# Graph stage: zero-row products that close each chunk, transposes in another order; other work placement at the passage and at the end

**Trace summary.** One profiled execution on the slowest core, in us unless ns is written; L12 is line 12 of the kernel. 1 busy time (PEld: TensorE's weight loads), 2 busy tenths in 40 slices (PEclk: granted clock), 3 DMA queues, 4 the chain that ended last, 5 costly groups with the idle time before them and its releaser, 6 DMA issues.

```text
span 1529.4 us, 19892 instructions
## 1 busy us (share of the span) xinstructions
PE 1317.4 (86%) x5892; PEld 862.7 (56%) x5892; DVE 907.7 (59%) x1472; ACT 616.4 (40%) x1066; POOL 903.5 (59%) x568
## 2 busy tenths in 40 slices
PE   6997799889888830898999999999999999999974
PEld 3645576667666620564565556555565655556532
DVE  3541666577667631456576667667575765766644
ACT  0221323342443222244455545446445544455451
POOL 2002654675477343145578778669588677787793
PEclk9999999999899965798999999999999999999977
DMA  9545222433352145324234343244253243433310
GB/s 299 192 166 140 94 88 87 174 126 138 138 196 93 60 165 220 116 67 114 63 93 128 89 128 101 71 128 119 63 143 105 67 135 94 115 108 90 105 42 28
DMA packets 108787, 179.35 MB, mean 117 GB/s; under 512 B 42913, under 2 KB 52449, under 8 KB 103441
## 3 DMA queue, kind: packets, MB, share of 16 engines
q1 hardware_dynamic: 96576, 143.93, 30.9%
q10 hardware_dynamic: 12112, 34.24, 7.4%
HBM read 81.06 MB, written 46.17 MB: 83 GB/s over the span
## 4 chain that ended last, share of the span: by engine, by line
PE 20%; POOL 17%; DVE 9%; issue 8%; ACT 3%; DMA 2%; SPq 1%; ACTq 1%; POOLq 0%; DVEq 0%
POOL acc L1058 8%; PE a_bank L1480 4%; PE a_bank L1443 4%; DVE rden L1331 4%; POOL acc L1053 3%; PE a_bank L1456 3%; PE a_bank L67 2%; PE a_bank L68 2%; PE a_bank L69 2%; DVE mx L1313 2%; PE a_bank L1491 2%; POOL h L1082 2%; POOL tn L1081 2%; ACT pt L1205 1%; DMA pt<-in_wp_t 1%
## 5 line engine op out<-in xcount | busy, mean ns | idle before, releaser
L1313 DVE TENSOR_REDUCE mx<-a_bank 128x1 f32<-128x512 f32 x512 | 341.4, 673 | 271.8 <-PE a_bank L1456 270.3
L1205 ACT ACTIVATE pt<-a_bank 128x512 f32<-128x512 f32 x512 | 302.0, 597 | 378.7 <-PE a_bank L1443 360.3
L1058 POOL TENSOR_TENSOR acc<-acc,pt 128x1024 f32<-128x1024 f32 x128 | 305.0, 2383 | 18.3 <-ACT pt L1205 9.7
L1443 PE MATMUL a_bank<-sq_stack,sk_stack 98*128 98x512 f32 x512 | 227.0, 446 | 31.9 <-DMA sq_stack<-sht 15.4
L1456 PE MATMUL a_bank<-sk_stack,sq_stack 96*128 96x512 f32 x512 | 219.6, 432 | 20.2 <-DVE mx L1313 19.8
L1053 POOL TENSOR_TENSOR acc<-pt 128x1024 f32<-128x1024 f32 x64 | 152.8, 2387 | 117.6 <-PE a_bank L1491 78.7
L1443 PEld LDWEIGHTS a_bank<-sq_stack,sk_stack 98*128 98x128 f32 x512 | 98.2, 192 | 158.5 <-issue 95.6
L811 PE MATMUL g_bank<-m,sf 128*128 128x320 f32 x512 | 147.5, 432 | 1.9 <-issue 1.9
L1456 PEld LDWEIGHTS a_bank<-sk_stack,sq_stack 96*128 96x128 f32 x512 | 99.6, 195 | 67.5 <-DVE mx L1313 54.5
L1331 DVE RECIPROCAL rden<-a_bank 128x128 f32<-128x128 f32 x128 | 119.8, 940 | 21.5 <-PE a_bank L1491 21.5
L67 PE MATMUL a_bank<-hh,wqkh 128*128 128x512 f32 x256 | 103.9, 406 | 30.1 <-DVE wqkl L1401 30.0
(11 more groups left out here) (166 smaller groups left out, 2498.1 us busy)
## 6 DMA issues: line engine op xcount, KB each, us to landing
sq_stack<-qh SPq DMA_DIRECT2D x256, 64.0 KB, 2.0
sk_stack<-kh SPq DMA_DIRECT2D x256, 64.0 KB, 2.1
m_rows<-mout SPq DMA_DIRECT2D x8, 1280.0 KB, 5.0
m<-m_rows SPq DMA_DIRECT2D x8, 1280.0 KB, 5.7
xraw<-in_x_t SPq DMA_DIRECT2D x8, 1024.0 KB, 7.6
xn<-in_x SPq DMA_DIRECT2D x8, 1024.0 KB, 7.4
h_rows<-xn ACTq DMA_DIRECT2D x8, 1024.0 KB, 3.9
t_rows<-houth SPq DMA_DIRECT2D x8, 1024.0 KB, 7.9
```

What stands on the lines that cost most here:

```text
L1058: nc.gpsimd.tensor_tensor(acc[:, two, :], acc[:, two, :], pt[:, step + 1, two, :], ALU.add).then_inc(s["sum_done"], 1)
L1205: nc.scalar.activation(pt[:, i, 2 * half + k, :], bank[:, k, :], ACT.Exp).then_inc(s["exp_done"], 1)
L1313: nc.vector.reduce_max(mx[:, half, k, n:n + 1], bank[:, 2 + e % 2, :], AX).then_inc(s["emax_done"], 1)
L1443: nc.tensor.matmul(bank[:, k, :], sk[0:3 * DH + 2, c % 2, j, i * P:(i + 1) * P], sq[0:3 * DH + 2, c % 2, j, :], start=True, stop=True).the ...
```

**Timings so far.**

- median of three timed runs: 1535.47 us (1534.55 to 1535.77)
- the profiled execution: 1531.31 us, span 1529.4 us
- busy in the span: TensorE 1317.4 us (86%), VectorE 907.7 (59%), GpSimd 903.5 (59%), ScalarE 616.4 (40%)
- TensorE's busy tenths in 40 slices: 6997799889888830898999999999999999999974
- its granted clock in tenths: 9999999999899965798999999999999999999977

**Task.**

```python
# layer 0, per batch: graph attention to the first 20 rows, 16 heads, two directions
q_exp = where(v.sum(-1) == 0, 0, q)            # a zero row gets no condition
self_feat = concat([v, q_exp]) @ W_self.T + b_self
output = self_feat
for d in range(2):
    A = (adj if d == 0 else adj.swapaxes(1, 2))[:, :, :20, :]
    aff = where(A.sum(-1) > 0, qh @ kh.T / sqrt(32), NEG) + (A @ w_bias + b_bias)
    output += (softmax(aff) @ kv) @ Wout[d] + bout[d]
x = v + relu(output)
# layer 1, per batch: self-attention between two conditioned layer norms, 16 heads
h = sln(x, w)                                  # gamma(w) * layernorm(x) + beta(w)
q, k, val = split(h @ Wqkv.T + bqkv)
out = (softmax(q @ k.T) / sqrt(512)) @ val
h1 = out @ Wp.T + bp + x
y = sln(h1, w) + h1
```

**Modification.** In the prologue `vparts` uses the storage of `wself_raw`. In the graph stage the zero-row products of three chunks follow the third chunk's products, with the wait for `z` ahead of them, and the fourth chunk's stands alone; the banks are named in another order. TensorE transposes the first two weight tiles, each behind one eviction, and the older normalised rows behind them. ScalarE converts the second weight tile ahead of the older rows. The first two matrices of layer 1 are loaded in steps 1 and 2 of the graph stage, into the storage of `v`. The last rows of the graph stage are scaled, split and given their bias by VectorE, ScalarE and GpSimd together. The layer-1 weights are split by quarters. In the last batch's last two chunks TensorE sums the keys with products by ones in place of GpSimd; the output products of the last batch for three of four feature chunks are done in its last chunk; and what is left goes by 128 columns. The diff, cut to its core (the other `key_sum` calls of `batch` get the same `final` condition):

```diff
-        SFB = (0, 6, 7, 1)
+        SFB = (6, 7, 0, 1)
...
+                if isinstance(b, int) and b < 3:
+                    sp.dma_start(t["v"][:, b - 1], d["wqkv_t"][:, b - 1, :].rearrange("(c p) o -> p c o", p=P)
+                                 ).then_inc(t["w_in"][b - 1], 16)
...
-            lo_rows(B - 1)
-            for i in range(NT):
-                add_bp(B - 1, i)
+            for f in (0, 2):
+                pool.wait_ge(s["hh_done"], 4 * (B - 1) + f + 1)
+                nc.gpsimd.tensor_tensor(houtl[:, f, :], hout[:, f, :], houth[:, f, :].bitcast(F32),
+                                        ALU.subtract).then_inc(s["hl_done"], 1)
...
                 self_features(b, par)
                 for i in range(TILES):
                     hi_weights(b - 1, i)
-                    if i < FC:
-                        if not (isinstance(b, int) and b == 1):
-                            scale_ln(b - 2, i)
-                        if not last:
-                            hi_chunk(b + 1, i)
+                    if i >= 1 and not (isinstance(b, int) and b == 1):
+                        scale_ln(b - 2, i - 1)
+                    if i < FC and not last:
+                        hi_chunk(b + 1, i)
...
             for i in range(TILES):
                 hi_weights(B - 1, i)
-                if i < FC:
-                    scale_ln(B - 2, i)
-                    hi_rows(B - 2, i)
+                if i >= 1:
+                    scale_ln(B - 2, i - 1)
+                    hi_rows(B - 2, i - 1)
             normalise(B - 1)
+            act.wait_ge(s["t_stored"], 32 * (B - 1))
             for f in range(FC):
-                scale_ln(B - 1, f)
-                hi_rows(B - 1, f)
+                act.wait_ge(s["ho_done"], f + 1)
+                nc.scalar.activation(houth[:, f, :], hout[:, f, :], ACT.Copy).then_inc(s["hh_done"], 1)
             store_h(B - 1)
...
+                    if i == NT + 1 and has_next:
+                        nonzero_rows(b + 1)
...
+            dve.wait_ge(s["gb_in"], 16 * 2 * FC)
+            dve.wait_ge(s["hl_done"], 4 * (B - 1))
+            for f in range(FC):
+                dve.wait_ge(s["lnt_ready"], 4 * (B - 1) + f + 1)
+                nc.vector.tensor_scalar(hout[:, f, :], bank[:, 2 + f, :], gcol[:, f, B - 1:B], bcol[:, f, B - 1:B],
+                                        ALU.mult, ALU.add).then_inc(s["ho_done"], 1)
+            for f in (1, 3):
+                dve.wait_ge(s["hh_done"], 4 * (B - 1) + f + 1)
+                nc.vector.tensor_tensor(houtl[:, f, :], hout[:, f, :], houth[:, f, :].bitcast(F32),
+                                        ALU.subtract).then_inc(s["hl_done"], 1)
+            for i in range(NT):
+                nc.vector.tensor_tensor(xn[:, i, :], xn[:, i, :], bp[:, :], ALU.add).then_inc(s["hb_done"], 1)
...
                 for o in range(FC):
-                    if o == FC - 1:
-                        pe.wait_ge(s["z_done"], b + 1)
                     out, col = bank[:, SFB[o], :], slice(o * P, (o + 1) * P)
                     for f in range(FC):
                         mm3(nc, out, t["w1h"][:, f, col], t["w1l"][:, f, col], xh[:, f, :], xl[:, f, :], f == 0, False)
-                for o in range(FC):
-                    nc.tensor.matmul(bank[:, SFB[o], :], t["sq"][:, o * P:(o + 1) * P], z[:, :],
-                                     start=False, stop=True).then_inc(s["sf_ready"], 1)
+                    if o == FC - 2:
+                        pe.wait_ge(s["z_done"], b + 1)
+                    for k in {FC - 2: range(FC - 1), FC - 1: (FC - 1,)}.get(o, ()):
+                        nc.tensor.matmul(bank[:, SFB[k], :], t["sq"][:, k * P:(k + 1) * P], z[:, :],
+                                         start=False, stop=True).then_inc(s["sf_ready"], 1)
...
-            def attention(b):
+            def attention(b, former):
+
+                def evicted(o):
+
+                    return (4 * b + 4 + o) if not isinstance(b, int) else min(4 * b + 4 + o, 4 * B)
 
                 pe.wait_ge(s["w_done"], 4 * b + 4)
-                pe.wait_ge(s["v_in"], 16 * len(PIECES) * b + 16 * len(PIECES))
-
-                pe.wait_ge(s["sf_done"], (4 * b + 8) if not isinstance(b, int) else min(4 * b + 8, 4 * B))
                 for i in range(TILES + 1):
                     if i < TILES:
-                        if i >= 2:
+                        if i < 2:
+                            pe.wait_ge(s["sf_done"], evicted(i + 1))
+                        else:
                             pe.wait_ge(s["wl_done"], TILES * b + i - 1)
                         for n in range(NT):
                             last = nc.tensor.transpose(
                                 bank[:, 6 + i % 2, n * P:(n + 1) * P],
                                 e[:, n].rearrange("p h e k -> p (h e k)")[:, i * P:(i + 1) * P], t["ident"][:, :].bitcast(F32))
                         last.then_inc(s["wtr_ready"], 1)
+                    if i == 1:
+                        if former:
+                            ln_t(b - 1, 1)
+                        pe.wait_ge(s["v_in"], 16 * len(PIECES) * b + 16 * len(PIECES))
+                        pe.wait_ge(s["sf_done"], evicted(4))
                     if i >= 1:
                         pe.wait_ge(s["wl_done"], TILES * b + i)
                         for g, (k, c) in enumerate(GROUPS):
...
-        raw = tuple(pt[:, k] for k in range(4))
+        raw = (v[:, 0], v[:, 1], pt[:, 0], pt[:, 1])
...
+        def final(b, c):
+
+            return isinstance(b, int) and b == B - 1 and c >= 2
+
+        END = (QB, 2, 3, KB)
...
-                    if not start(b, c):
+                    if not start(b, c) and not final(b, c - 1):
                         key_sum(*(ahead(b, c, -1) if c else (b - 1, 3)), 1, 2)
...
-                    key_sum(b, c, 0, 0)
+                    if not final(b, c):
+                        key_sum(b, c, 0, 0)
...
-            key_sum(B - 1, FC - 1, 1, 2)
-            output_lo(B - 1, FC - 1)
+            for p in range(NT):
+                col = slice(p * P, (p + 1) * P)
+                pool.wait_ge(s["ob_done"], 4 * B + p)
+                nc.gpsimd.tensor_tensor(ol[:, FC - 1, col], rden[:, 1, col], oh[:, FC - 1, col].bitcast(F32),
+                                        ALU.subtract).then_inc(s["ol_done"], 1)
...
-            for k in range(4):
-                act.wait_ge(w_in[k], 16)
-                nc.scalar.activation(hi_lo[k][0], raw[k], ACT.Copy).then_inc(s["w_hi"], 1)
+            split_hi(0, range(FC))
+            split_hi(1, range(FC))
             project(0, 0, 0)
+            split_hi(2, range(FC))
             project(0, 0, 1)
             for i, src in enumerate((OB, XB, 0)):
                 values(0, 0, i, src)
+            split_hi(3, range(FC))
             project(0, 1, 0)
...
-            output_hi(B - 1, FC - 1)
+            for p in range(NT):
+                n, col = 4 * B + p, slice(p * P, (p + 1) * P)
+                act.wait_ge(s["o_done"], n)
+                nc.scalar.activation(oh[:, FC - 1, col], rden[:, 1, col], ACT.Identity,
+                                     bias=bvs[:, FC - 1:FC]).then_inc(s["oh_done"], 1)
+                act.wait_ge(s["oh_done"], n)
+                nc.scalar.activation(rden[:, 1, col], rden[:, 1, col], ACT.Identity,
+                                     bias=bvs[:, FC - 1:FC]).then_inc(s["ob_done"], 1)
...
-            for c in range(2):
-                lo_part(0, c, 0)
-                lo_part(0, c, 1)
+            def split_lo(k):
+                for f in range(FC):
+                    dve.wait_ge(s["w_hi"], FC * k + f + 1)
+                    nc.vector.tensor_tensor(hi_lo[k][1][:, f, :], raw[k][:, f, :], hi_lo[k][0][:, f, :].bitcast(F32),
+                                            ALU.subtract).then_inc(s["w_lo"], 1)
+
+            split_lo(0)
+            split_lo(1)
+            lo_part(0, 0, 0)
+            split_lo(2)
+            lo_part(0, 0, 1)
+            lo_part(0, 1, 0)
+            lo_part(0, 1, 1)
...
-            for piece in range(4):
-                reciprocals(B - 1, FC - 1, piece)
-            quotients(B - 1, FC - 1)
+            for p in range(NT):
+                col = slice(p * P, (p + 1) * P)
+                reciprocals(B - 1, FC - 1, p)
+                if p == 0:
+                    dve.wait_ge(s["pv_done"], 8 * B)
+                dve.wait_ge(s["rden_done"], 16 * (B - 1) + 12 + p + 1)
+                nc.vector.scalar_tensor_tensor(rden[:, 1, col], bank[:, OB, col], float(D) ** -0.5, rden[:, 1, col],
+                                               ALU.mult, ALU.mult).then_inc(s["o_done"], 1)
...
+                if final(b, c):
+                    if part == 0 and c == 2:
+                        pe.wait_ge(s["h1_done"], 4 * b - 1)
+                    if part == 0 and c == 3:
+                        pe.wait_ge(s["sh_lo"], 2 * FC * B)
+                        pe.wait_ge(s["rden_done"], 4 * (G - 1))
```

(131 more changed lines are left out.)

**Outcome.** Run time went down by 1.5%.

The changed kernel takes 1513.82 us, median of four runs (1507.37 to 1517.22), against 1535.62 us (1534.55 to 1536.06) before it: a ratio of 0.9854, interval 0.9818 to 0.989. It is faster by 21.8 us (1.5%) where 31 were forecast, and the time lies 1.8 us above the range. The profiled execution took 1511.84 us, with a span of 1510.0 us, 19.4 us less than the span before.

A forecast was written before the change was run, and what follows sets the result against it. The prediction took chains through all engines to set the graph stage, and GpSimd's sums and reciprocals, in series, the end. Gains of 0, 14 and 17 us sum to 31 us, giving 1504 us, range 1495 to 1512.

The forecast's parts named there:

- the end of the last batch: Last chunk and what follows: 12 us for sums, 3 for reciprocals, 3 for output products, less 1, together 17 us gained.
- Graph steps: Seven graph-stage steps: first weight product waits for VectorE's untouched label chain, idle is only redistributed, so 0 us.
- the stretch at half clock: Graph steps: the clock dip after the idle stays; strongest counter-case, 10 us longer per step, costs 35 us, giving 1539 us.
- Last graph attention and passage: Final graph attention and passage to layer 1: weight conversion, shared row work and weights already there gain 14 us together.
- The second weight tile: Final graph attention: ScalarE converts it before its 7.52 us store wait, so one tile's products go under it, 3 us.
- The rows at the end of the stage: Behind the last transposes: VectorE adds bias faster than GpSimd's 4.92 us and splits are shared, 3 us.
- The first two weight matrices at hand: Passage: TensorE's first product, which waited 30.04 us, is then held by the t_rows loads, about 8 us sooner.
- The sums that leave: Kernel's end: GpSimd's sums, 1481.91 to about 1495.6, are in series with all else; TensorE summing keys gains 12 us.
- Added TensorE work that fills waits: Last chunk: some 12 us of extra TensorE work fits into existing waits, with no cost counted.
- The tail: After the last chunk: 3 us from reciprocals overlapped with what follows, less 1 us for VectorE's longer tail.
- reciprocals, quotient and split by 128 columns: Kernel's end: last chunk finished by columns, so the 3.40 us of reciprocals overlaps what follows, gaining 3 us.
- Output products done early: Last batch's last chunk: output products done ahead fill TensorE's waits there, gaining 3 us.

**Why the prediction was wrong in its size and right in its direction.**

The direction was right, and the forecast of 1504 us was 9.8 us too low; the measured time, 1513.82 us, is 21.8 us below the kernel before, and lies 1.8 us outside the range. The profiled spans differ by 19.4 us. The main cause of the gain is the last graph step with the passage to the attention stage, which gave 13.4 of them. The main cause of the miss is the end of the last batch, which gave 4.8 us where 17 were forecast. "Last part" here is the time from GpSimd's first multiplication by gamma for the seventh batch's result, ahead of everything that changed at the end, to the end: 99.3 us before, 94.4 us in the changed kernel. With the old end put back alone it took 99.1 us, and the kernel took 1517.22 us.

- **Graph steps, forecast 0: right in sum, partly by luck.** The reason given was that the first weight product waits for VectorE's label chain, which the change does not touch. In the step at 370 us it starts 22.05 us behind the step's first product in both kernels, although three of the four zero-row products close earlier. The forecast also held that the stretch at half clock stays as it was, and it did not. The granted clock of the second step fell from 0.94 to 0.88, where TensorE now waits 4.75 us at once, and that of a later step rose from 0.90 to 0.97. The second and third steps took 110.4 us in place of 105.3, and the four behind them 205.3 in place of 211.6. With only the graph stage's old order put back these stretches took 102.8 and 211.4 us, and the kernel took 1514.24 us, no difference: lost and gained time cancel.
- **Last graph attention and passage, forecast 14 us: 13.4, right in sum.** These parts are read from the two traces; no run took one of them out. The second weight tile goes ahead of the wait for the store: 3.0 us, as forecast. The rows at the end of the stage were to give 3 us and gave 1.2. The forecast counted the bias on GpSimd, which did get shorter (4.92 us there, 2.49 us on VectorE), but it is not the bias that ends the stage: in both kernels the stage ended 9.3 us after the store of the split rows was issued. The first two weight matrices at hand, and split by quarters, gave 8.9 us, against 8: the first layer-1 product came 14.7 us sooner, and the stage had ended 5.8 us sooner. How this divides between the early load and the split by quarters was not tried apart. That the load stands in early graph steps is not what counts: with the two matrices loaded after the graph steps the same stretch took 304.1 us against 304.0.
- **The sums that leave, forecast 12 us: the step that failed.** The forecast took the whole stretch of GpSimd's sums, 1481.91 to 1495.6, as being in series with all else. But exponentials ran until 1489.93 beside them, so only 5.7 us of sums lay behind the last exponential, and weighted values ran beside those. From the last exponential to the point where reciprocals and quotients could go on took 6.8 us before and 3.8 us after: the sums that left gave 3.1 us there. The chain of waits names one engine at a time; it does not say that the others had finished. The kernel before, in the order ScalarE's last exponential, GpSimd's last sums, TensorE's wait for sums in the last chunk:

```profile
1489.33 0.60 ACT L1205 ACTIVATE pt<-a_bank 128x512 f32<-128x512 f32 x1 [3.64 <-PE a_bank L1443]
```

```profile
1490.73 4.83 POOL L1058 TENSOR_TENSOR acc<-acc,pt 128x1024 f32<-128x1024 f32 x2 [0.43 <-POOL acc L1053]
```

```profile
1475.62 1.24 PE L1491 MATMUL a_bank<-acc,ones 128*32 128x512 f32 x8 [4.20 <-POOL acc L1058]
```

- **Added TensorE work that fills waits, forecast to cost nothing: wrong in part.** Some 12 us of products went into a chunk in which TensorE had waited 4.2 us for the sums. From the last part's start the last exponential started 5.6 us later, at 64.8 us where it had been 59.2. The rest of the 12 us did go into waits, as TensorE was idle for 6.5 us of that chunk before and 3.2 after, and its granted clock there was 0.93 in place of 0.69. With the weights loaded late and the same end, that clock was 1.00 and the last exponential started at 61.9 us, 2.7 us later than before. The cost comes from the output products: with these behind the last chunk, and the sums still on TensorE, the last exponential started at 58.7 us, 0.5 us sooner than before.
- **The tail: right in kind.** From the end of the last exponential the kernel took 39.5 us before and 29.0 us after, 10.5 us less. Of these, 3.1 us are the sums (above). From there to the first output product of the last feature chunk took 7.1 us before and 1.8 us after: reciprocals, quotient and split by 128 columns gave 5.3 us where 3 were forecast. From that product to the end took 25.6 and 23.4 us, with fewer output products left; the 1 us that the forecast took off for a longer tail on VectorE does not show as a loss. The 5.6 us of the chunk have to be paid from the 10.5, which leaves 4.9 us.
- **Output products done early, forecast 3 us: not shown to be worth anything.** With them behind the last chunk the last exponential came 6.1 us sooner, the tail was 5.4 us longer, and the kernel took 1511.86 us (1510.17 to 1514.53), within the changed kernel's own runs (1507.37 to 1517.22).

The division of the tail is read from two traces; the sums by TensorE and the work by columns were not tried apart.

**What to carry to other kernels.**

When a chain names a slow engine at the end of a pipeline, find when the others really finished (here the last exponential), and count as gain only what lies behind that. Work moved onto the engine that already paces a stage is not free: read its waits in that stage (4.2 us for the sums here) before adding 12 us; here it delayed the last exponential by 2.7 to 5.6 us, by output products whose early place was not shown to gain anything. An engine's order can be changed ahead of a wait that another chain ends, and little moves but the clock. What paid was to have at hand, in storage that is free, what the next stage needs.

**What the runs showed of the hardware.**

In the second graph step TensorE waited 4.75 us at once in the changed kernel, and the granted clock behind that wait was 0.50. In the kernel before it waited 2.0 and 1.1 us with transposes between them, and the clock behind was 1.00. Both the longest wait and the sum differ, so it is not shown which of them counts. Nor do the waits alone decide: with the old order put back, the same 2.0 and 1.1 us were followed by two products of 0.50 and 0.41 us, and then by 3.5 us at a granted clock of 0.51.

Two subtractions on VectorE beside one on GpSimd, timelines of the two engines in the changed kernel:

```profile
578.05 2.38 DVE L788 TENSOR_TENSOR houtl<-hout,houth 128x512 fp32r<-128x512 f32 x2
```

```profile
578.03 1.26 POOL L575 TENSOR_TENSOR houtl<-hout,houth 128x512 fp32r<-128x512 f32 x1 [0.28 <-ACT houth L673]
```

```profile
L788 DVE TENSOR_TENSOR houtl<-hout,houth x2: 679/1231/1783, 578.1 to 579.8; 128x512 fp32r<-128x512 f32 x2
```

The one that ran beside GpSimd took 1.78 us, the other 0.68 us. So splitting the rows between the two engines did not halve the time: the four subtractions took 4.0 us from first to last, where GpSimd alone had taken 5.25 us. The page "SBUF — State Buffer" of the Trainium skill (Who interferes with whom) says that a VectorE instruction with two inputs in SBUF contends with a GpSimd instruction that reads SBUF; this trace agrees.

The steady part of the attention stage, from the first batch's result to the seventh's, has the same instructions in all six profiles and took 636.9 to 643.1 us, with granted clocks of 0.997 to 0.987. Differences of 3 us between medians of four runs say little. The stretches between landmarks say more, but they vary too: the same last part took 91.5, 94.4 and 94.5 us in three profiles.
